# Loops written out on five engines, and the expert numbers loaded behind the first shared up projection

### Which function is being tuned?

```python
def _rk4_step(q, p, drive, coupling, bias):        # state: 64 x 512, T = 64 steps one after the other
    dq1, dp1 = _derivative(q, p, drive, coupling, bias)      # tanh(q) @ coupling.T and cubic terms
    dq2, dp2 = _derivative(q + 0.5 * DT * dq1, p + 0.5 * DT * dp1, drive, coupling, bias)
    dq3, dp3 = _derivative(q + 0.5 * DT * dq2, p + 0.5 * DT * dp2, drive, coupling, bias)
    dq4, dp4 = _derivative(q + DT * dq3, p + DT * dp3, drive, coupling, bias)
    q_next = q + DT / 6.0 * (dq1 + 2 * dq2 + 2 * dq3 + dq4)
...
def _L0_ffn_ref(x, gate_w, gate_bias, shared_gw, shared_dw, up_w, down_w):   # 4096 tokens x 512
    yg = xf @ shared_gw.T
    y, g = jnp.split(yg, 2, axis=-1)
    shared = jax.nn.silu(g) * y @ shared_dw.T                # hidden 704, here two jobs of 352
    scores = jax.nn.sigmoid(xf @ gate_w.T)
    _, topk_idx = jax.lax.top_k(scores + gate_bias, TOPK)    # 2 of 8 experts
...
    for e in range(N_EXPERTS):
        we = jnp.sum(jnp.where(topk_idx == e, w, 0.0), axis=-1)
        g_e, u_e = jnp.split(xf @ up_w[e].T, 2, axis=-1)     # hidden 352
        out = out + (jax.nn.silu(g_e) * u_e) @ down_w[e].T * we[:, None]
...
x = x + ffn(rk4 over the 64 steps)
```

### What was edited?

The loops `TAKING`, `MAIN` and `REST` become Python loops on all five engines, so that each pass is written out. `pos.it` is then a Python number, and `Pos` gives constants where it gave expressions in a register. The form of some operands stays the one for loops (`pos.it is not None`). In TensorE's `tile_part` the load of the expert numbers moves behind `up_of(pos, 0, qp, shared(0))`.

```diff
@@ block.sync; the same edit on gpsimd, scalar, vector and tensor, each loop of them
-            with sp.Fori(0, WTILES - 2) as it:
+            for it in range(0, WTILES - 2):
                 tile_part(Pos(it=it, **TAKING), True, True, True, False)
...
-            with sp.Fori(0, NMAIN - 1) as it:
+            for it in range(0, NMAIN - 1):
                 tile_part(Pos(it=it, **MAIN), True, False, True, True)
...
-            with sp.Fori(0, NTAIL - 1) as it:
+            for it in range(0, NTAIL - 1):
                 pos = Pos(it=it, **REST)
...
@@ block.tensor
                         router(pos)
+                        up_of(pos, 0, qp, shared(0))
                         if experts:
                             e = experts_of(pos, -1 if before else 0, 3 if last else 2)
-                        up_of(pos, 0, qp, shared(0))
                     if ffn and i == 1:
                         rows_turn(pos)
...
-            with pe.Fori(0, NMAIN) as it:
+            for it in range(0, NMAIN):
                 tile_part(Pos(it=it, **MAIN), True, True, True, True)
```

More of the change, by code:

```diff
@@ L524, in _ @@
             tile_part(FIRSTS, True, True, True, False, False)
-            with pool.Fori(0, WTILES - 2) as it:
+            for it in range(0, WTILES - 2):
                 tile_part(Pos(it=it, **TAKING), True, True, True, False, False)
@@ L528, in _ @@
             tile_part(FIRSTX, True, False, True, True, False)
-            with pool.Fori(0, NMAIN) as it:
+            for it in range(0, NMAIN):
                 tile_part(Pos(it=it, **MAIN), True, False, True, True, True)
@@ L537, in _ @@
             add_result(pos, 0)
-            with pool.Fori(0, NTAIL - 1) as it:
+            for it in range(0, NTAIL - 1):
                 for x in range(2):
@@ L658, in _ @@
             tile_part(FIRSTS, True, True, True, False, False)
-            with act.Fori(0, WTILES - 2) as it:
+            for it in range(0, WTILES - 2):
                 tile_part(Pos(it=it, **TAKING), True, True, True, False, False)
@@ L662, in _ @@
             tile_part(FIRSTX, True, False, True, True, False)
-            with act.Fori(0, NMAIN) as it:
+            for it in range(0, NMAIN):
                 tile_part(Pos(it=it, **MAIN), True, False, True, True, True)
@@ L669, in _ @@
             tail_part(pos)
-            with act.Fori(0, NTAIL - 2) as it:
+            for it in range(0, NTAIL - 2):
                 tail_part(Pos(it=it, **REST))
@@ L965, in _ @@
             tile_part(FIRSTS, True, True, True, False)
-            with dve.Fori(0, WTILES - 2) as it:
+            for it in range(0, WTILES - 2):
                 tile_part(Pos(it=it, **TAKING), True, True, True, False)
@@ L969, in _ @@
             tile_part(FIRSTX, True, False, True, True)
-            with dve.Fori(0, NMAIN - 1) as it:
+            for it in range(0, NMAIN - 1):
                 tile_part(Pos(it=it, **MAIN), True, False, True, True, True)
@@ L981, in _ @@
             tail_part(pos, True)
-            with dve.Fori(0, NTAIL - 1) as it:
+            for it in range(0, NTAIL - 1):
                 tail_part(Pos(it=it, **REST))
@@ L1144, in _ @@
             tile_part(FIRSTS, True, True, False, False)
-            with pe.Fori(0, WTILES - 2) as it:
+            for it in range(0, WTILES - 2):
                 tile_part(Pos(it=it, **TAKING), True, True, False, False)
@@ L1171, in _ @@
             expert_turn(pos, 2)
-            with pe.Fori(0, NTAIL - 2) as it:
+            for it in range(0, NTAIL - 2):
                 pos = Pos(it=it, **REST)
```

### What does the profiler show before the change?

How to read it: one execution, slowest core, us unless ns; L and a number is a source line. 1 busy time by engine, 2 the same in 40 slices (tenths; PEclk the granted TensorE clock), 3 DMA queues, 4 the chain that set the end, 5 groups by cost and what they waited for, 6 DMA issues and landing times.

```text
span 1557.5 us, 53454 instructions
## 1 busy us (share of the span) xinstructions
PE 1325.7 (85%) x18596; PEld 947.8 (61%) x18597; DVE 1214.3 (78%) x3707; ACT 734.9 (47%) x1836; POOL 827.2 (53%) x1008
## 2 busy tenths in 40 slices
PE   4675667899999999999999999999999999898885
PEld 3554455666666666666666666666666666654553
DVE  7899998888888888889888888888888888731110
ACT  5666564444544444444544544444445444422222
POOL 6676665555555555555555555555555556431111
PEclk9887788999999999999999999999999999998988
DMA  5344331122222222222122222222222222243333
GB/s 145 113 134 124 114 116 34 50 50 62 61 61 61 54 54 58 61 61 52 50 60 61 58 53 54 54 61 61 61 54 59 53 61 61 55 118 68 60 61 48
DMA packets 79936, 106.48 MB, mean 68 GB/s; under 512 B 28240, under 2 KB 37840, under 8 KB 79888
## 3 DMA queue, kind: packets, MB, share of 16 engines
q1 hardware_dynamic: 63760, 67.77, 15.3%
q0 software_dynamic: 16128, 38.09, 12.5%
HBM read 58.82 MB, written 47.00 MB: 68 GB/s over the span
## 4 chain that ended last, share of the span: by engine, by line
DVE 34%; PE 24%; issue 19%; ACT 12%; DMA 6%; DVEq 2%; SPq 1%; POOL 1%; ACTq 0%; POOLq 0%
PE ps_g L1020 5%; PE ps_y L1034 5%; PE ps_u L1020 5%; ACT tanh L550 4%; ACT tanh L553 4%; DVE tanh L710 3%; DVE q L747 3%; ACT th L552 3%; DMA result<-y,tok 2%; DVE r_o L821 2%; DVE tanh L722 2%; DVE th L772 2%; PE ps_rk L997 2%; PE ps_rk L1002 2%; PE ps_rk L998 2%
## 5 line engine op out<-in xcount | busy, mean ns | idle before, releaser
L997 PE MATMUL ps_rk<-th,cw 128*128 128x64 f16 x4096 | 288.7, 197 | 104.9 <-ACT th L552 93.9
L997 PEld LDWEIGHTS ps_rk<-th,cw 128*128 128x128 f16 x4096 | 265.7, 100 | 133.1 <-ACT th L552 113.8
L550 ACT ACTIVATE tanh<-q 128x256 f32<-128x256 f32 x257 | 99.5, 387 | 448.6 <-DVE q L747 270.8
L1034 PE MATMUL ps_y<-w,ht 128*128 (+3 forms) x1224 | 300.7, 393 | 2.1 <-DVE ht L898 2.1
L454 POOL TENSOR_TENSOR vel<-q,p 128x256 f32<-128x256 f32 x256 | 232.5, 908 | 129.4 <-DVE q L747 113.9
L998 PE MATMUL ps_rk<-th,cw 128*128 128x64 f16 x4096 | 287.9, 197 | 0.0
L1020 PE MATMUL ps_g<-w,qp 128*128 128x352 f16 x768 | 240.0, 325 | 37.6 <-issue 37.6
L1020 PE MATMUL ps_g<-w,x_t 128*128 x864 | 262.5, 316 | 4.4 <-ACT x_t L597 2.8
L998 PEld LDWEIGHTS ps_rk<-th,cw 128*128 128x128 f16 x4096 | 262.9, 100 | 4.3
L1020 PE MATMUL ps_u<-w,x_t 128*128 x864 | 262.1, 316 | 0.0
L465 POOL TENSOR_TENSOR p<-p,vel 128x256 f32<-128x256 f32 x192 | 140.1, 730 | 188.0 <-ACT vel L558 177.5
(11 more groups left out here) (149 smaller groups left out, 2685.0 us busy)
## 6 DMA issues: line engine op xcount, KB each, us to landing
x_in<-expert_rows SPq DMA_DIRECT2D x72, 256.0 KB, 2.7
result<-res SPq DMA_DIRECT2D x33, 256.0 KB, 2.0
drv<-in_drive SPq DMA_DIRECT2D x64, 128.0 KB, 2.1
res<-in_rows SPq DMA_DIRECT2D x32, 256.0 KB, 3.7
x_in<-in_up SPq DMA_DIRECT2D x20, 256.0 KB, 2.7
y<-in_up SPq DMA_DIRECT2D x20, 256.0 KB, 2.7
x_t<-in_up SPq DMA_DIRECT2D x10, 256.0 KB, 2.8
x_in<-in_down SPq DMA_DIRECT2D x10, 256.0 KB, 2.6
```

What stands on the lines that cost most here:

```text
L550: act.activation(tanh, src[:], ACT.Tanh).then_inc(s["tanh_rdy"], 1)
L997: mm(ps_rk[:, o], lo, th[:, 0, k], start=o == k == 0, stop=False)
L1034: last = mm(ps_y[:], ht[0:hn, a, k], weights(hn, b, UP + k * N, N), start=first and k == 0 and a == b, stop=final and k == len(HK) - 1 and ...
```

### What were the times without the change?

| | before |
|---|---|
| time, median of 3 | 1555.11 us |
| the profiled execution's own time | 1559.32 us |
| its span | 1557.5 us |
| instructions in the profile | 53454 |
| busy: TensorE matmul, VectorE, ScalarE, GpSimd | 85%, 78%, 47%, 53% |
| chain that ended last: VectorE, TensorE, "issue", ScalarE, DMA | 34%, 24%, 19%, 12%, 6% |
| DMA, mean over the span | 68 GB/s |
| of that, instruction queues q8 and q14 | 28 and 20 packets, 0.46 and 0.16 MB |

### What was expected?

TensorE's matmuls were taken to bound the main loop, busy 37.66 of 41.00 us, with at most 3.34 us to give back. Gains of 23 us (load), 8 us (straight code) and 4 us (tail) sum to 35: 1520 us, range 1492 to 1546.

### What happened to the run time?

Change in run time: -4.2%.

The changed kernel takes 1489.59 us (median of 4 runs, 1487.86 to 1492.47) against 1555.36 us for the kernel before in the same comparison (4 runs, 1554.55 to 1556.06). The ratio is 0.9579, with a 95% interval of 0.956 to 0.9599: 65.8 us less. The profiled executions have spans of 1557.5 and 1486.1 us, 71.4 us apart: the profiled execution of the kernel before (1559.32 us) was slower than its four timed ones, and that of the changed kernel (1487.86 us) was as fast as its fastest.

What follows compares the result with a forecast made beforehand.

Steps and rivals of the forecast that it cites:

- The load's term: Between router and first shared up projection on TensorE: moving the load hides 0.9 of 1.42 us, 23 us over 26 tiles.
- the straight main loop: Main loop written out: less register arithmetic and no branches, 0.17 us per VectorE stage, counted as 0.3 us per tile, 8 us.
- The stretch behind the chain: Tail, whose chain runs over SyncE's register loads and result writes: straight code gains 4 us, an estimate without a row.
- The strongest way to end slower: TensorE stalls fetching some twenty times the instructions: 4 us lost per main-loop tile, 1620 us; slower by over 0.2%: 0.12.

### Why was the prediction wrong?

The prediction was faster, 1520 us in a range of 1492 to 1546 us; it is 1489.6 us. The direction and the main mechanism were right. The load's term was far too small and that of the straight main loop a little, and what the clock gives, in four long tiles and behind the chain, was left out: all in the same direction.

**The main cause is the moved load, and it was mis-sized.** The predicted step: TensorE idles 1.42 us in front of the first shared up projection while its sequencer loads the expert numbers; behind the projection I let 0.9 us of it be hidden, 23 us in all. With the load moved alone and every loop kept, the kernel took 1506.2 us against 1557.1 us, 50.8 us less, and an ordinary tile fell from 41.24 to 39.66 us, 1.58 us. The whole load is hidden, in loop code as in straight code. VectorE's wait for TensorE fell with it, from 46.8 us in 24 waits to 4.6 us in 23. The estimate took its lower bound from a gap of 0.83 us in the loop over the last expert tiles: 1.42 - 0.83 = 0.59 us was taken for what the queued work hides there. The rows of the load itself say otherwise (line, engine, with PEldq for TensorE's sequencer, duration in ns min/median/max, first and last start). In the kernel before, in the main loop, with the register instructions that belong to it:

```profile
L1071 PEldq FUSED_REGOPS  x4: 46/148/151, 776.2 to 777.7; - x4
L1071 PEldq SEQ_ASSERT  x3: 18/18/18, 777.4 to 777.9; - x3
L1071 PEldq TENSOR_LOAD <-todo x1: 770/770/770, 776.3 to 776.3; - x1
```

behind the chain:

```profile
L1071 PEldq TENSOR_LOAD <-todo x1: 772/772/772, 1422.9 to 1422.9; - x1
```

and in the changed kernel:

```profile
L1071 PEldq TENSOR_LOAD <-todo x1: 767/767/767, 750.4 to 750.4; - x1
```

The load and the register work behind it hold the next matmul back for 777.99 - 776.3 = 1.7 us. Behind the chain it began at 1422.9, 1.1 us before the work queued ahead of it ended at 1424.03, and 1424.86 - 1422.9 = 1.96 us before the next matmul. So 1.1 us was hidden there and not 0.59, and the whole was longer, with two more of the sequencer's instructions (lines 1132 and 1020) behind the load's own. That gap stands once among the eight loads behind the chain. In the changed kernel it begins at 750.4, when the array is at the seventh of the projection's 24 matmuls and has 753.27 - 750.4 = 2.9 us of work left, more than 1.7. What decides is the work queued in front of the load, and that could have been worked out beforehand: 24 matmuls of 0.15 us are 3.6 us. The test of it put the load behind 6 of the 24 matmuls: 0.9 us of work ahead of it, a gap of 0.38 us again, 39.82 us a tile and 1498.3 us.

The Trainium skill, "TensorE: Matmul & The Clock Gate", gives TensorE's queue a depth of 64 in its opening table, so the sequencer can be far ahead of the array; the trace agrees, with the load started while 17 matmuls and their weight loads still lay ahead. The Trainium skill, "Advanced Engine Details and Errata", section "Sequencer and Instruction Queues", says that other engine instructions can be queued while the sequencer executes a control instruction. For this load the trace does not agree: the shared up projection uses none of the loaded numbers, and yet in the kernel before its first matmul starts at 777.99 us, right behind the last of the load's instructions (777.9 us), with TensorE idle.

**Idle time understates a gap.** 1.40 us idle were 1.53 us from start to start, and 1.58 us per tile, because the idle time begins only at the modelled end of the last matmul.

**Straight code in the main loop: size near, place wrong.** I put 0.17 us on every stage, because VectorE went from one state to the next in 4.34 us in a straight stretch and 4.51 us in the loop, and counted 0.3 us per tile of it. In the changed kernel, all straight, the same interval is 4.50 us: that difference was never the loop's. It is the length of one small VectorE operation (L817), 0.50 us in that early stretch and 0.67 us in the loop, and 0.66 us in the changed kernel too. Straight code gives 0.44 us per tile on top of the move (39.66 to 39.22), 11 us in 25 tiles where I counted 8. VectorE's own loop is 0.30 of the 0.44: with it alone kept, a tile took 39.52 us. It shows at two places, 0.14 to 0.18 us at the edge of the loop and 0.16 us at waits against values computed in registers. Which of the other loops makes the last 0.14 us was not tried. With all code straight and the load left in front of the up projection, the kernel took 1523.8 us, 33.2 us less than before; so either part alone is a gain, and together they give 65.8 us, less than the sum of 84.0: either part alone already removes the four long tiles of the next paragraph, and their gains per tile, 1.58 and 0.53 us, add up to 2.11 us where both together give 2.02.

**The clock was left out.** Four of the 25 tiles took 1.7 us longer before, 6.8 us, because TensorE's clock fell to 1.2 GHz during the up projection behind the gap (granted 0.59 and 0.56 in two windows of 2 us). One of these tiles lent me its wait of VectorE for TensorE, 3.45 us; in an ordinary tile it is 1.75 us. With the main loop left as it was and only the loops behind the chain written out, there were four such tiles again, two of them at other places. They went when the load was moved, and also when the code was made straight with the gap left at 1.30 us, 0.1 us shorter than before; what sets them is open.

**The stretch behind the chain: 4 us counted, 11.0 us found.** The term itself was about right: 3.3 us (30.6 to 27.3) are less register work and issue time in its chain, about 5 us on average over eight profiles. The rest goes with the granted clock, 0.88 before and 0.91 after. With only these loops written out the kernel took 1546.3 us against 1556.2 us, but with only these loops kept in the changed kernel it took 1483.2 us, no slower than without them. Over eight profiles the stretch took from 158.1 us at a granted clock of 0.88 to 138.2 us at 0.96. Why one kernel gets the higher clock there was not settled.

**The strongest way to end slower did not happen.** I gave 0.12 to TensorE stalling for instructions, of which I took some twenty times as many to be fetched. Five times as many bytes were fetched, 3.12 MB, and none of TensorE's matmuls has a wait for its own issue in 950 us of the main part. The Trainium skill, "Runtime: NRT & Kernel Launch", section "Instruction fetch mechanics", says that the sequencer fetches the next block of 16 KiB while it executes and that this is mostly hidden; the trace agrees for q8, with 2.51 MB in 153 packets, 16.4 KB each, while those of q14 are half as large (0.61 MB in 74). VectorE, not TensorE, stood still three times for 0.40 us, about 1 us in 25 tiles, probably for instructions.

The sum as it came out, by spans: the move 25 x 1.58 = 39.5 us, straight code 25 x 0.44 = 11 us, the low clock in long tiles 5 us (6.8 less what the three stops and smaller differences take back), the stretch behind the chain 11 us, start and last chain tile 5 us: 71.5 us of 71.4. The medians are 65.8 us apart. Against the 35 us predicted the load's term is short by 16.5 us, the largest part; straight code by 3, the stretch behind the chain by 7, and the clock and the two ends by 10.

### What carries over to other kernels?

A run-time register load on TensorE costs nothing if it stands behind enough queued matmuls: compare the time from the load's start to the next matmul (1.7 us here) with the work queued in front of it since the engine's last real wait (0.45 us of router before, 3.6 us more of projection after). Take the size of a gap from start to start, over an ordinary tile and over the list of all tiles, not from one row. And before a difference between straight and loop code is put on the loop, look whether both stretches do the same work.

### What was not expected of the hardware?

- The load of the expert numbers takes TensorE's sequencer 0.77 us, and with the register operations behind it the next matmul comes 1.7 us after its start; a constant address instead of a computed one saves about 0.1 us of the gap (1.40 to 1.30 us).
- The sequencer was at the load while 17 of 24 matmuls with their weight loads still lay ahead in the queue. Behind the load the queue got nothing while the load and its register instructions ran: with it in front of the projection, matmuls that don't use the numbers came 1.7 us after its start.
- Loops cost little here: 0.44 us of 41 us a tile over all engines, 0.30 of it on VectorE. Written out, VectorE's code has three stops of 0.40 us in 25 tiles that the loop does not have.
- In the stretch behind the chain, where two groups of transfers are 40% of the chain (23.8% and 16.4% in the kernel before), the same work took 138.2 to 158.1 us, in order of the granted clock, 0.96 to 0.88.
